# Attention 2: the causal mask of the transposed scores moves into spare rows of the row pickers, with a 64 by 64 product for the last 36 queries

## The chip, the cores and the metric

One Trainium2 chip, all 8 of its cores. The batch of 64 sequences is split into 8 per core; the cores run the same program on their own sequences and do not talk to each other. The metric is the device time of one launch in microseconds (us), that of the slowest core.

## What is computed

A block of an early-fusion transformer. 16 image tokens are embedded and put before 128 text tokens, so a sequence has 144 tokens of 256 features. Then follow a full (unmasked) attention with 16 heads, a causal latent attention with 16 heads, and a mixture of 8 experts with 2 chosen per token, beside one shared expert. The change lies in the causal attention, called attention 2 here:

```python
q = (x @ Wq).reshape(b, t, H, D).transpose(0, 2, 1, 3)
ckv = x @ Wkva
kv_latent, k_rope = (ckv[:, :, :R], ckv[:, :, R:])
kv = (kv_latent @ Wkvb).reshape(b, t, H, NOPE).transpose(0, 2, 1, 3)
...
q = jnp.concatenate([q_nope, _rope(q_rope)], axis=-1)
k = jnp.concatenate([kv, _rope(k_rope)], axis=-1)
v = jnp.concatenate([kv, jnp.zeros_like(k_rope)], axis=-1)
att = jnp.einsum('bhqd,bhkd->bhqk', q, k) / jnp.sqrt(jnp.float32(D))
mask = jnp.tril(jnp.ones((t, t), dtype=bool))
att = jnp.where(mask, att, jnp.float32(-jnp.inf))
att = jax.nn.softmax(att, axis=-1)
y = jnp.einsum('bhqk,bhkd->bhqd', att, v)
```

Here t = 144, H = 16, D = 64. Everything is float32, and the kernel keeps that precision by splitting numbers into high and low parts.

## The kernel before

The program is written by hand, engine by engine: the order in each engine's block in `build` is the order of its queue, and semaphores tie the engines together. It has a start (embedding, weights), a loop over 8 sequences for attention 1 (up to about 155 us), a loop over 8 sequences for attention 2 (about 155 to 313 us), and the experts (to the end). "Sequence s" below is a turn of the loop of attention 2, with s from 0 to 7. Each loop is software-pipelined: while turn s does the attention of sequence s, it also makes the norm of sequence s + 2, the projections of sequence s + 1, and the output projection of sequence s - 1.

Scores are made twice in attention 2. First with queries on partitions (`scores`, four groups G of four heads, 128 queries by 128 keys per head, and `scores_rem` for the last 16 queries of all heads, as two tiles of 128 rows by 144 keys), only to find each query's maximum: VectorE takes it (`maxima`, L1069; `maxima_rem`, L1075). The negated maxima are split into a high and a low bf16 part, 18 columns each, and turned by one product (`turn_max`, L929) into rows, which ScalarE copies to `nt` (`max_rows`, L1170): 36 rows of 128 that mean something, out of 128 partitions.

Then the scores are made again transposed, keys on partitions and queries along the free dimension (`scores_t`, four groups): the product of the keys' high part with the stacked queries (L939), that with the keys' low part (L940), and per head a product of `onehot` with `nt` (L944) that adds the row of that head's negated maxima to all keys. `onehot` is a row picker: 18 places, each with a one in the high and the low row of one head, the same for all 128 keys. ScalarE's exponential of this (`exps`, L1176) gives the probabilities, which are weighed with the values (`weigh`, L968 and L971, on tiles of 32 output columns of the array) and normalised at the end. `scores_t_rem` does the transposed scores of the last 16 queries (L954 to L959) and `exps_rem` their exponentials (L1184, L1185).

The causal mask is added by products as well: an identity times a table of 0 and -1e30 that is broadcast over the heads. Such a product opens each accumulation in `scores` (L901, 512 columns), `scores_rem` (L914, 288 columns) and `scores_t` (L938, 512 columns):

```python
pe.matmul(b, ident[:], spread(mask_main_t, 1, HPG), start=True, stop=False)
pe.matmul(b, roped_hi[p][:, GROUPS, 0:P], q, start=False, stop=False)
pe.matmul(b, roped_lo[p][:, GROUPS, 0:P], q, start=False, stop=False)
```

The order around the change, in turn s. TensorE: rope projection of s + 1 (L875), `weigh` of the second pair and `weigh_rem` (L985) of s - 1, `scores` and `scores_rem` of s with the other projection (L858) after the first group, `project_v` (L886), `project_out` of s - 1 (L996), `turn_max`, `scores_t` 0, `mean` (L837), `scores_t` 1 and 2, `var` of s + 2 (L845, which waits for GpSimd's sum of squares, L1204), `weigh` of the first pair, `scores_t` 3, `scores_t_rem`. ScalarE: the casts of the stacked queries to bf16 (`cast`, L1160), groups 0 and 1, `rope_raw` of s + 1 (L1141, L1142), the reciprocals of s - 1 (L1191, L1193), the other casts, `nope_high` of s + 1 (L1132, L1135), `max_rows`, the exponentials with the norm of s + 2 between them, `exps_rem`, and in turns 1 to 5 the high parts of the expert weights (L1582, L1583). In the last turn there is no next sequence, and the gate of the experts (L1408) stands after `scores_t` 0.

SyncE's queue stacks the queries of s + 1 with 16 DMAs (`stack`, L804: four slots of four transfers of 72 KB, on-chip to on-chip) into one of two buffers `b_stacks`. It starts when ScalarE has made the high part (L1135) and it ends with the slot of the low rope part; the first `cast` of the next turn waits for all 16.

The tables are loaded by GpSimd's queue in the loop of attention 1 (`load_tables`, L791 and L793), after VectorE has cleared all of `onehot` (`prepare`, L1240); TensorE waits for them before the first projection of attention 2.

Of the kernel before, what the change touches and what calls it, by code (L numbers as in the profile page):

```python
# [58 lines left out]
def spread(ap, axis, n):  # L59


    a = ap.unsqueeze(axis)
    shape = list(a.shape)
    shape[axis] = n
    return a.to_broadcast(shape)
# [645 lines left out]
def attention2(nc, ctx, sem, dram, ps, h, x2, shared, embed_sem, first_sem, raw_weights, seqs):  # L711
# [10 lines left out]
    ROWS = HEADS + 2  # L722
    ones_avg, eps, ident = shared.ones_avg, shared.eps, shared.ident
# [65 lines left out]
    def load_tables(pool):  # L789

        pool.dma_start(masks[:], dram["masks"]).then_inc(sem["tables"], 16)  # L791
        pool.wait_ge(sem["const"], CONST)
        pool.dma_start(onehot[0:2 * ROWS], dram["onehot2"]).then_inc(sem["tables"], 16)  # L793

# [113 lines left out]
    def scores_rem(pe, s, p):  # L908

        pe.wait_ge(sem["cast"], (GROUPS + 1) * (s + 1))  # L910
        need(pe, sem["ou"], PAIRS * (s - 1) + 1)
        b = ps[:, 2, :]
        keys = roped_b[p][:, GROUPS, :], keys_b[p][:]
        pe.matmul(b[:, 0:2 * T], ident[:], spread(mask_rem, 1, 2), start=True, stop=False)  # L914
        for t in range(2):
            for i in range(2):
                mm = pe.matmul(b[:, t * T:(t + 1) * T], stack_rem[:, t * P:(t + 1) * P], keys[i], start=False,
                               stop=(t == 1 and i == 1))
        mm.then_inc(sem["s"], 1)
# [11 lines left out]
    def scores_t(pe, s, p, G, v_read=None):  # L931
# [6 lines left out]
        pe.matmul(b, ident[:], spread(mask_main_t, 1, HPG), start=True, stop=False)  # L938
        pe.matmul(b, roped_hi[p][:, GROUPS, 0:P], q, start=False, stop=False)  # L939
        pe.matmul(b, roped_lo[p][:, GROUPS, 0:P], q, start=False, stop=False)  # L940
        if G == 0:
            pe.wait_ge(sem["nt"], s + 1)
# [224 lines left out]
    def max_rows(act, s):  # L1167

        act.wait_ge(sem["nmt"], s + 1)
        act.activation(nt[:], ps[:, 7, 0:P], ACT.Copy).then_inc(sem["nt"], 1)  # L1170
# [64 lines left out]
    def prepare(dve):  # L1235

        dve.memset(ones[:], 1.0)
        dve.memset(nmax_parts[:], 0.0)
        dve.memset(prob_qq[:], 0.0)
        dve.memset(onehot[:], 0.0).then_inc(sem["const"], 1)  # L1240

    WEIGHTS, TABLES = 16 * 6, 16 * 2
# [481 lines left out]
def host_layouts(a):  # L1724
# [71 lines left out]
    f["onehot2"] = np.broadcast_to((row == place).astype(np.float32)[:, :, None], (2 * rows, rows, P))  # L1796
# [664 lines left out]
```

## Time and profile before

| | |
|---|---|
| median of 3 runs | 420.04 us |
| lowest and highest | 418.97 and 420.3 us |
| time of the profiled execution | 418.99 us |
| its span, first to last instruction, slowest core (core 3) | 417.2 us |
| spans of the other cores | 415.2 to 416.8 us |
| TensorE busy, matmuls and weight loads | 87% and 74% of the span |
| VectorE, ScalarE, GpSimd busy | 58%, 54%, 39% |

The span leaves 1.8 us of the profiled execution's time outside, before the first and after the last instruction. A busy share is an average over stages with different limits. TensorE's own busy time counts the pipeline's depth, so that two products in a row overlap in it; what a product adds to a row of products is read from the chain of waits, where each piece ends as the next begins. All rows of one core are those of core 3.

### The profile page before, as it was taken

What the parts mean: (1) busy time and instruction counts of PE and PEld (TensorE: products, weight loads), DVE (VectorE), ACT (ScalarE), POOL (GpSimd) and SP (SyncE); (2) the same over time, 40 slices, a digit from 0 to 9 for tenths busy, and PEclk for the clock granted to TensorE, in tenths of its full rate; (3) what the DMA queues carried; (4) which work ended last, traced back from release to release, by engine and by line L of the source; (5) the groups of instructions that cost most, each with busy time, mean ns of one, the idle gap of its engine ahead of it and who ended that gap; (6) DMA issues with size and microseconds to landing.
All of it is one profiled execution on the core that took longest, in us unless ns stands there. A gap on an engine that the chain in (4) does not pass through costs nothing.

```text
span 417.2 us, 9937 instructions; the slowest of 8 cores (415.2 to 417.2 us)
## 1 busy us (share of the span) xinstructions
PE 362.3 (87%) x3776; PEld 310.0 (74%) x3776; DVE 243.3 (58%) x679; ACT 226.2 (54%) x513; POOL 163.9 (39%) x193
## 2 busy tenths in 40 slices
PE   4477589888898788999999899998799999999996
PEld 4465467676675567878787778776678989998996
DVE  5163679888888828456575757563642443544433
ACT  1154166768756645567676767676554453343331
POOL 2255345565433516251715242433402633442331
PEclk9596599999999789999999999999989999999999
DMA  7968855644550222434333332313000000100101
GB/s 174 302 145 175 159 165 131 134 109 89 111 133 0 51 66 61 97 108 121 78 120 81 113 85 70 90 26 96 19 2 2 2 0 2 38 2 0 39 1 38
DMA packets 22527, 33.73 MB, mean 81 GB/s; under 512 B 5916, under 2 KB 14012, under 8 KB 22480
## 3 DMA queue, kind: packets, MB, share of 16 engines
q1 hardware_dynamic: 20896, 31.84, 30.0%
q0 software_dynamic: 864, 0.85, 1.6%
q8 instruction: 30, 0.49, 0.5%
q10 hardware_dynamic: 720, 0.41, 0.5%
q14 instruction: 17, 0.14, 0.1%
HBM read 18.54 MB, written 5.90 MB: 59 GB/s over the span
## 4 chain that ended last, share of the span: by engine, by line
PE 41%; issue 17%; DVE 14%; ACT 12%; POOL 12%; DMA 2%; ACTq 0%; POOLq 0%; DVEq 0%
PE psum L1433 10%; PE psum L1458 5%; PE psum L996 3%; DMA e_pos<-in_pos 2%; POOL b_roped_lo L1221 2%; PE psum L450 2%; ACT b_stack_b L1160 2%; PE psum L330 2%; DVE m_up L1476 1%; POOL a_rest L633 1%; POOL b_x L1210 1%; PE psum L875 1%; PE psum L968 1%; POOL a_part L639 1%; ACT b_rz L1191 1%
## 5 line engine op out<-in xcount | busy, mean ns | idle before, releaser
L1433 PE MATMUL psum<-m_xn,m_up 128*128 128x384 f32 x324 | 61.5, 339 | 0.0
L1433 PEld LDWEIGHTS psum<-m_xn,m_up 128*128 128x128 f32 x324 | 56.2, 188 | 0.9 <-issue 0.6
L1629 POOL TENSOR_TENSOR m_hidden<-m_hidden,m_hidden 128x384 fp32r<-128x384 f32 x26 | 26.9, 1034 | 57.8 <-ACT m_hidden L1608 57.8
L1608 ACT ACTIVATE m_hidden<-m_hidden 128x384 fp32r<-128x384 f32 x26 | 13.6, 525 | 46.8 <-DVE m_hidden L1544 41.0
L1541 DVE TENSOR_TENSOR m_gated<-psum,m_silu 128x384 f32<-128x384 f32 x23 | 12.8, 558 | 40.2 <-PE psum L1433 25.8
L1215 POOL TENSOR_TENSOR b_with_cos<-b_raw,b_rope_cos 128x720 f32<-128x720 f32 x8 | 13.7, 1714 | 56.2 <-ACT b_raw L1142 56.2
L1458 PE MATMUL psum<-m_hidden,m_down 128*128 128x384 f32 x156 | 31.2, 336 | 0.0
L592 ACT ACTIVATE a_prob<-psum 128x576 f32<-128x576 f32 x32 | 20.8, 649 | 14.6 <-PE psum L420 14.2
L330 PE MATMUL psum<-a_xn,a_wqk 128*128 128x144 f32 x128 | 22.9, 336 | 5.4 <-DVE a_xn L465 3.1
L1458 PEld LDWEIGHTS psum<-m_hidden,m_down 128*128 128x128 f32 x156 | 27.5, 188 | 0.0
L495 DVE TENSOR_REDUCE a_nmax<-psum 128x4 f32<-128x576 f32 x32 | 24.1, 754 | 3.7 <-PE psum L377 3.1
L330 PEld LDWEIGHTS psum<-a_xn,a_wqk 128*128 128x128 f32 x128 | 20.1, 225 | 7.0 <-issue 4.6
L1232 POOL TENSOR_TENSOR b_ot<-b_ouz,b_rz 128x576 f32<-128x576 f32 x8 | 14.7, 1843 | 26.1 <-ACT b_rz L1193 26.1
L1176 ACT ACTIVATE b_prob<-psum 128x512 f32<-128x512 f32 x32 | 18.9, 591 | 9.2 <-PE psum L944 9.2
L1069 DVE TENSOR_REDUCE b_nmax<-psum 128x4 f32<-128x512 f32 x32 | 21.2, 681 | 2.2 <-PE psum L904 2.1
L875 PE MATMUL psum<-b_xr,b_wq_rope 128*128 128x144 f32 x128 | 17.8, 292 | 2.6 <-DVE b_xr L1031 2.1
L633 POOL TENSOR_TENSOR a_rest<-a_qk,a_part 128x288 f32<-128x288 f32 x16 | 11.8, 738 | 20.8 <-ACT a_part L572 20.8
L1160 ACT ACTIVATE b_stack_b<-b_stacks 128x512 bf16<-128x512 f32 x32 | 18.2, 616 | 2.2 <-DMA b_stacks<-b_roped_lo 2.2
L939 PE MATMUL psum<-b_stacks,b_roped_hi 128*128 128x512 f32 x32 | 19.3, 603 | 0.0
L875 PEld LDWEIGHTS psum<-b_xr,b_wq_rope 128*128 128x128 f32 x128 | 16.1, 190 | 3.9 <-DVE b_xr L1031 3.2
L858 PE MATMUL psum<-b_xr,b_wq_nope 128*128 128x144 f32 x128 | 17.5, 290 | 1.2 <-ACT a_probrem L593 0.8
L1601 ACT ACTIVATE m_silu<-psum 128x384 f32<-128x384 f32 x27 | 13.1, 486 | 9.9 <-PE psum L1433 9.8
(249 smaller groups left out, 1002.0 us busy)
## 6 DMA issues: line engine op xcount, KB each, us to landing
a_stacks<-a_spill SPq DMA_DIRECT2D x48, 144.0 KB, 3.8
a_spill<-a_part SPq DMA_DIRECT2D x32, 144.0 KB, 2.8
b_stacks<-b_nope SPq DMA_DIRECT2D x64, 72.0 KB, 2.0
b_stacks<-b_roped_hi SPq DMA_DIRECT2D x32, 72.0 KB, 2.0
b_stacks<-b_roped_lo SPq DMA_DIRECT2D x32, 72.0 KB, 2.1
m_raw_up<-in_up SPq DMA_DIRECT2D x4, 512.0 KB, 4.5
m_raw_down<-in_down SPq DMA_DIRECT2D x4, 256.0 KB, 4.5
h<-in_txt SPq DMA_DIRECT2D x2, 448.0 KB, 7.3
```

The source lines that it names most:

```text
L330: mm = pe.matmul(ps[:, qk_bank(n, which), t * T:(t + 1) * T], wqk[:, k, 2 * which + t, :], xn[n % STAGES][:, k, :], start=(k == 0), stop=( ...
L495: dve.tensor_reduce(nmax[:, 0, HPG * g:HPG * g + HPG].rearrange("p (b j) -> p b j", b=2), two_heads(b).rearrange("p b (j k) -> p b j k", j ...
L592: act.activation(prob[g % 2][:].rearrange("p (b j) q -> p b (j q)", b=2), two_heads(b), ACT.Exp, scale=HD1 ** -0.5)
L858: mm = pe.matmul(ps[:, first_bank(n) + g // 2, (g % 2) * T:(g % 2 + 1) * T], wq_nope[:, k, g, :], xr[:, k, :], start=(k == 0), stop=(k == ...
L875: mm = pe.matmul(ps[:, first_bank(n) + g // 3, (g % 3) * T:(g % 3 + 1) * T], w, xr[:, k, :], start=(k == 0), stop=(k == DT - 1))
L939: pe.matmul(b, roped_hi[p][:, GROUPS, 0:P], q, start=False, stop=False)
L1069: dve.tensor_reduce(nmax[:, HPG * G:HPG * G + HPG], ps[:, G % 2, :].rearrange("p (m k) -> p m k", m=HPG), AX.X, ALU.max, negate=True).then ...
L1160: act.activation(stack_b[:, own, :], places(p)[:, own, 0:P].bitcast(F32), ACT.Copy).then_inc(sem["cast"], 1)
L1176: act.activation(prob_of(s, G)[:], ps[:, 4 + G % 2, :].rearrange("p (m q) -> p m q", m=HPG), ACT.Exp, scale=0.125).then_inc(sem["exp"], 1)
L1433: mm = pe.matmul(gu[b][w][:, 0:width], up_parts[a][:, i, k, w, :], xn_parts[p][x][:, k, :], start=(j == 0 and k == 0), stop=(j == 2 and k ...
L1458: mm = pe.matmul(y[t][:, 0:width], down_parts[a][:, i, t * P:(t + 1) * P], hidden_parts[b][x][:], start=(i == 0 and j == 0), stop=(i == AL ...
L1629: pool.tensor_tensor(hidden_parts[b][1][:], hidden[b][:], hidden_parts[b][0][:].bitcast(F32), ALU.subtract).then_inc(sem["lo"], 1)
```

## The change

`scores_t` no longer opens with the 512-column mask product. The rows 36 to 127 of `nt` and `onehot`, which held zeros, now carry a mask: row 36 + r of `nt` is -1e30 at query r and 0 elsewhere, and row 36 + r of the picker is 1 for all keys above r, so that the four L944 products, as they stand, also add -1e30 wherever the key is above the query, for the first 92 queries. For queries 92 to 127 only keys of the upper half can be above, and a product of 64 by 64 (the identity's lower right quarter as weights, 4 x 36 = 144 columns moving, output on partitions 64 to 127) adds their mask. It stands third, between the low part's product and the pickers.

`max_rows` writes 36 partitions of `nt` in place of 128. In `scores_rem` the mask product moves from first to last, and covers the 16 last keys alone: 2 x 16 columns in place of 288. The picker table comes whole from DRAM (128 rows in place of 36), with one more small table for `nt`: three DMAs of GpSimd's queue in place of two, and no clearing of `onehot` by VectorE and no wait for it. `scores` and `scores_t_rem` keep their mask products.

```diff
--- before.py
+++ after.py
@@ -720,6 +720,8 @@
     RT = HPG + 1
     CONST, PROBS = 1, 3
     ROWS = HEADS + 2
+    SPARE = 2 * ROWS
+    LATER = P - SPARE
     ones_avg, eps, ident = shared.ones_avg, shared.eps, shared.ident
     waited = sb("b_waited", [1, 1])
     stacks = [sb(f"b_stacks{i}", [P, HEADS * T], F32R) for i in range(2)]
@@ -788,9 +790,8 @@
 
     def load_tables(pool):
 
-        pool.dma_start(masks[:], dram["masks"]).then_inc(sem["tables"], 16)
-        pool.wait_ge(sem["const"], CONST)
-        pool.dma_start(onehot[0:2 * ROWS], dram["onehot2"]).then_inc(sem["tables"], 16)
+        for dst, name in ((masks[:], "masks"), (onehot[:], "row_of"), (nt[SPARE:], "hidden_from")):
+            pool.dma_start(dst, dram[name]).then_inc(sem["tables"], 16)
 
     def stack(sp, n, q):
 
@@ -911,11 +912,12 @@
         need(pe, sem["ou"], PAIRS * (s - 1) + 1)
         b = ps[:, 2, :]
         keys = roped_b[p][:, GROUPS, :], keys_b[p][:]
-        pe.matmul(b[:, 0:2 * T], ident[:], spread(mask_rem, 1, 2), start=True, stop=False)
         for t in range(2):
             for i in range(2):
-                mm = pe.matmul(b[:, t * T:(t + 1) * T], stack_rem[:, t * P:(t + 1) * P], keys[i], start=False,
-                               stop=(t == 1 and i == 1))
+                pe.matmul(b[:, t * T:(t + 1) * T], stack_rem[:, t * P:(t + 1) * P], keys[i], start=(t == 0 and i == 0),
+                          stop=False, skip_group_check=True)
+        mm = pe.matmul(b[:, 0:2 * T].rearrange("p (t k) -> p t k", t=2)[:, :, P:], ident[:], spread(mask_rem[:, P:], 1, 2),
+                       start=False, stop=True, skip_group_check=True)
         mm.then_inc(sem["s"], 1)
 
     def turn_max(pe, s, n_var):
@@ -935,9 +937,11 @@
         need(pe, sem["exp"], GROUPS * s + G - 1)
         b = ps[:, 4 + G % 2, :]
         q = places(p)[:, HPG * G:HPG * G + HPG, 0:P]
-        pe.matmul(b, ident[:], spread(mask_main_t, 1, HPG), start=True, stop=False)
-        pe.matmul(b, roped_hi[p][:, GROUPS, 0:P], q, start=False, stop=False)
+        half = slice(P // 2, P)
+        pe.matmul(b, roped_hi[p][:, GROUPS, 0:P], q, start=True, stop=False)
         pe.matmul(b, roped_lo[p][:, GROUPS, 0:P], q, start=False, stop=False)
+        pe.matmul(b[half].rearrange("p (m q) -> p m q", m=HPG)[:, :, LATER:], ident[half, half],
+                  spread(mask_main_t[half, LATER:], 1, HPG), start=False, stop=False)
         if G == 0:
             pe.wait_ge(sem["nt"], s + 1)
         for m in members:
@@ -1167,7 +1171,7 @@
     def max_rows(act, s):
 
         act.wait_ge(sem["nmt"], s + 1)
-        act.activation(nt[:], ps[:, 7, 0:P], ACT.Copy).then_inc(sem["nt"], 1)
+        act.activation(nt[0:SPARE], ps[0:SPARE, 7, 0:P], ACT.Copy).then_inc(sem["nt"], 1)
 
     def exps(act, s, G):
 
@@ -1236,10 +1240,9 @@
 
         dve.memset(ones[:], 1.0)
         dve.memset(nmax_parts[:], 0.0)
-        dve.memset(prob_qq[:], 0.0)
-        dve.memset(onehot[:], 0.0).then_inc(sem["const"], 1)
-
-    WEIGHTS, TABLES = 16 * 6, 16 * 2
+        dve.memset(prob_qq[:], 0.0).then_inc(sem["const"], 1)
+
+    WEIGHTS, TABLES = 16 * 6, 16 * 3
 
     stage = Parts()
     stage.load_weights, stage.load_tables, stage.stack, stage.mean = (
@@ -1793,7 +1796,12 @@
     f["masks"] = masks
     rows = HEADS + 2
     row, place = np.arange(2 * rows)[:, None] % rows, np.arange(rows)[None, :]
-    f["onehot2"] = np.broadcast_to((row == place).astype(np.float32)[:, :, None], (2 * rows, rows, P))
+    row_of = np.zeros((P, rows, P), np.float32)
+    row_of[:2 * rows] = (row == place)[:, :, None]
+    first = np.arange(P - 2 * rows)
+    row_of[2 * rows:, :HEADS] = (np.arange(P)[None, :] > first[:, None])[:, None]
+    f["row_of"] = row_of
+    f["hidden_from"] = np.where(first[:, None] == np.arange(P)[None, :], np.float32(NEG), np.float32(0))
     f["ident"] = np.eye(P, dtype=np.float32)
     rows = np.arange(P)[:, None]
     f["quadrant"] = (rows // Q == np.arange(HPG)).astype(np.float32)
```

The order on TensorE, in a turn in the middle of attention 2, from `scores_t` 2 through `var` and the first pair of `weigh` to `scores_t` 3. The names are the products' output, then moving operand and weights (or the reverse); ident is the identity. Before:

```order
L938 MATMUL psum<-b_masks,ident 128x512
L939 MATMUL psum<-b_stacks,b_roped_hi 128x512
L940 MATMUL psum<-b_stacks,b_roped_lo 128x512
L944 MATMUL psum<-b_nt,b_onehot 128x128 x4
L845 MATMUL psum<-b_sqs,ones_avg 128x144
L968 MATMUL psum<-b_prob,b_v 32x128 x4
L971 MATMUL psum<-b_prob,b_ones 32x128 x4
L968 MATMUL psum<-b_prob,b_v 32x128 x4
L971 MATMUL psum<-b_prob,b_ones 32x128 x4
L938 MATMUL psum<-b_masks,ident 128x512
L939 MATMUL psum<-b_stacks,b_roped_hi 128x512
L940 MATMUL psum<-b_stacks,b_roped_lo 128x512
```

and with the change:

```order
L941 MATMUL psum<-b_stacks,b_roped_hi 128x512
L942 MATMUL psum<-b_stacks,b_roped_lo 128x512
L943 MATMUL psum<-b_masks,ident 64x4x36
L948 MATMUL psum<-b_nt,b_onehot 128x128 x4
L846 MATMUL psum<-b_sqs,ones_avg 128x144
L972 MATMUL psum<-b_prob,b_v 32x128 x4
L975 MATMUL psum<-b_prob,b_ones 32x128 x4
L972 MATMUL psum<-b_prob,b_v 32x128 x4
L975 MATMUL psum<-b_prob,b_ones 32x128 x4
L941 MATMUL psum<-b_stacks,b_roped_hi 128x512
L942 MATMUL psum<-b_stacks,b_roped_lo 128x512
L943 MATMUL psum<-b_masks,ident 64x4x36
```

The 512-column product at the head of each group is gone, and a product with 64 rows of weights and 4 x 36 columns stands between the low part (L942) and the pickers (L948).

The same engine in the same turn, from the last products of `scores` 3 through `scores_rem` to `project_v` and `project_out`. Before:

```order
L904 MATMUL psum<-b_roped_b,b_stack_b 128x128
L904 MATMUL psum<-b_keys_b,b_stack_b 128x128
L914 MATMUL psum<-b_masks,ident 128x288
L917 MATMUL psum<-b_roped_b,b_stack_rem 128x144
L917 MATMUL psum<-b_keys_b,b_stack_rem 128x144
L917 MATMUL psum<-b_roped_b,b_stack_rem 128x144
L917 MATMUL psum<-b_keys_b,b_stack_rem 128x144
L886 MATMUL psum<-ident_f,b_raw 128x32 x2
L996 MATMUL psum<-b_ot,b_wo 128x144 x8
```

and with the change:

```order
L905 MATMUL psum<-b_roped_b,b_stack_b 128x128
L905 MATMUL psum<-b_keys_b,b_stack_b 128x128
L917 MATMUL psum<-b_roped_b,b_stack_rem 128x144
L917 MATMUL psum<-b_keys_b,b_stack_rem 128x144
L917 MATMUL psum<-b_roped_b,b_stack_rem 128x144
L917 MATMUL psum<-b_keys_b,b_stack_rem 128x144
L919 MATMUL psum<-b_masks,ident 128x2x16
L887 MATMUL psum<-ident_f,b_raw 128x32 x2
L1000 MATMUL psum<-b_ot,b_wo 128x144 x8
```

The mask product is now behind the four products of `scores_rem`, with 2 x 16 columns in place of 288.

## Rows read from the trace of the kernel before

**Rows 1.** Chain of waits, turn 5: start us, us, what (with how many)

```profile
269.14 0.36 PE psum L968 x8
269.49 0.22 PE psum L971 x8
...
270.15 0.32 PE psum L938
...
271.17 0.17 PE psum L954
271.34 0.12 PE psum L955
```

**Rows 2.** Timeline of ScalarE: the first casts of turns 2, 3, 4, 6

```profile
193.30 1.14 ACT L1160 ACTIVATE b_stack_b<-b_stacks 128x512 bf16<-128x512 f32 x2
...
213.47 1.14 ACT L1160 ACTIVATE b_stack_b<-b_stacks 128x512 bf16<-128x512 f32 x2
...
234.10 1.15 ACT L1160 ACTIVATE b_stack_b<-b_stacks 128x512 bf16<-128x512 f32 x2 [0.34 <-DMA b_stacks<-b_roped_lo]
...
274.75 1.15 ACT L1160 ACTIVATE b_stack_b<-b_stacks 128x512 bf16<-128x512 f32 x2 [0.86 <-DMA b_stacks<-b_roped_lo]
```

**Rows 3.** Waits, 155 to 315 us: total us, times, longest us

```profile
ACT b_stack_b L1160 <- DMA b_stacks<-b_roped_lo: 2.2, 3, 1.0
...
PEld psum L886 <- DVE b_nope L1039: 1.5, 5, 0.3
```

**Rows 4.** Timeline of SyncE's queue: the last slots for turns 2, 3 and 6

```profile
188.80 2.43 SPq L804 DMA_DIRECT2D b_stacks<-b_roped_lo  x4
...
209.46 2.44 SPq L804 DMA_DIRECT2D b_stacks<-b_roped_lo  x4
...
269.74 3.50 SPq L804 DMA_DIRECT2D b_stacks<-b_roped_lo  x4
```

**Rows 5.** Timeline of TensorE, turn 3: idle before, and its releaser

```profile
227.66 0.51 PE L845 MATMUL psum<-b_sqs,ones_avg 128*128 128x144 f32 x2 [0.37 <-POOL b_sqs L1204]
```

**Rows 6.** Chain of waits, turn 0: start us, us, what

```profile
162.41 0.12 PE psum L914
162.54 0.25 PE psum L917 x4
...
166.65 0.22 PE psum L938
...
167.57 0.32 PE psum L845 x2
```

**Rows 7.** Chain of waits, the last turn (7)

```profile
306.70 0.43 PE psum L938
```

**Rows 8.** Chain of waits, attention 1: products on tiles of 32 columns

```profile
71.56 0.18 PE psum L420 x4
71.74 0.07 PE psum L377 x4
```

**Rows 9.** Timeline of GpSimd: the table load and what follows

```profile
44.89 0.59 POOL L793 DMA_DIRECT2D b_onehot<-in_onehot  x1
52.18 0.66 POOL L615 TENSOR_TENSOR a_sq<-a_xc 128x288 f32<-128x288 f32 x1 [6.70 <-DVE a_xc L458]
```

**Rows 10.** DMA issues: KB each, us to landing

```profile
b_onehot<-in_onehot POOLq DMA_DIRECT2D x1, 162.0 KB, 8.0
```

**Rows 11.** Windows: us, busy of each engine (count), granted clock, DMA share, GB/s

```profile
58.00:62.00 4.00, 3.96 (x56) 3.10 (x54) 3.15 (x8) 3.63 (x11) 2.21 (x4) 1.00 0.01 3
...
306.00:309.00 3.00, 3.00 (x14) 2.00 (x13) 2.01 (x11) 1.33 (x3) 0.27 (x1) 0.57 0.00 0
```

**Rows 12.** Line L875: duration min/median/max in ns, first and last start us

```profile
L875 PE MATMUL psum<-b_xr,b_wq_rope x128: 286/286/390, 122.1 to 274.4; 128*128 128x144 f32 x128
```

**Rows 13.** Timeline of VectorE at the start

```profile
6.31 1.02 DVE L1240 MEMSET b_onehot<- 128x1152 uint32 x1 [0.19 <-issue]
...
11.32 0.61 DVE L124 SCALAR_TENSOR_TENSOR h<-psum,e_bias,e_pos 128x128 f32<-128x128 f32 x2 [3.99 <-DMA e_pos<-in_pos]
```

## The prediction

> **What bounds the kernel now.** I read the chain of waits first, then, for attention 2, the timelines of ScalarE, SyncE and TensorE around the places where the chain changes engine. TensorE's busy share invites the belief that any product taken away is time won. The middle turns of attention 2 (1 to 5, (274.75 - 193.30) / 4 = 20.4 us each [rows 2]) say otherwise. Two loops run side by side in them and meet at ScalarE's first cast. One is the stacking: 16 transfers of SyncE's queue, which depend on ScalarE's high part and on nothing TensorE does late in a turn. The other is the chain with TensorE in it: output projection, residual, GpSimd's squares, `var`, `weigh`, `scores_t` 3, `scores_t_rem`, then ScalarE's last exponentials. In turn 6 the last slot is issued by 269.74 + 3.50 = 273.24 us and the cast starts at 274.75, so the landing takes 1.51 us more, and ScalarE had been idle for 0.86 us: the stacking is later there [rows 2, 4]. Turn 4 waits 0.34 us in the same way. With the same 1.51 us the transfers for turn 2 are in at 192.74 and those for turn 3 at 213.41, the casts start at 193.30 and 213.47: the TensorE chain is later by 0.56 and 0.06 us. Only three casts of all wait for the transfers [rows 3]: those of turns 4 and 6, and the first turn's next (turn 1), by the remaining 1.0 us; turns 5 and 7 do not, or hardly.
>
> Within a turn, `scores_t` 1 and 2 have room: `var` behind them waits 0.37 us for GpSimd [rows 5], and group 0 stands in the same stretch. So of the four mask products of a middle turn, only that of group 3 is on a path that matters. Turn 0 differs: there the chain runs straight through groups 0 to 2 into `var` without a wait [rows 6], and through `scores_rem` ahead of them. Turn 1's delay at the cast does not absorb this, since from there the chain runs on through `project_rope` on TensorE. The last turn has nothing beside it, and all four groups are on the path [rows 7]. In all, 3 + 6 + 4 = 13 of 32 products can count.
>
> **The change part by part.** All prices are for TensorE in a row of products, from the chain.
>
> *Removed:* a mask product of 512 columns, 0.22 us [rows 6].
>
> *Added, the product itself:* 4 x 36 = 144 columns. Four products of 144 bf16 columns take 0.25 us [rows 6], so 0.06.
>
> *Added, the way in and out of a smaller tile.* No 64 by 64 product is in the trace. The nearest rows are those with tiles of 32 columns. The four L420 products, the first on such tiles after full ones, take 0.18 us, and the four L377 behind them, already in that shape, 0.07 [rows 8]: 0.11 to get in. L968 after a full product takes 0.36, L971 behind it 0.22: 0.14 to get in [rows 1]. The full product L938 that follows L971 takes 0.32 [rows 1] where it takes 0.22 among full ones: 0.10 to get out. I take 0.11 + 0.10 = 0.21. The bounds are 0, if a tile of half the array can be entered while the last product runs, and 0.14 + 0.10 = 0.24. I stay with the rows' value, since what makes these products late seems to be weights that are not loaded ahead, which a tile of 64 shares with one of 32. By the Trainium skill's page TensorE: Matmul & The Clock Gate, in its Part 2, weights for the background buffer are pulled ahead of running products; held to be true here too, the way in and out is free and the sum is that of rival A below. By its page TensorEngine Tiling (Array Packing), section Key Properties, a change of tiling mode drains the engine, and the sum stays as here. The rows for tiles of 32 columns go with the second.
>
> *Added, hidden cover lost.* The keys' high part (L939) now follows a product of 128 or 144 columns in place of one of 512, under which its weights were loaded. L954 has the same kind of weights behind a 128-column product and takes 0.17, L955, of the same 256 columns behind L954, 0.12 [rows 1]: 0.05 more. Bounds 0 and 0.10, twice this.
>
> Per group: -0.22 + 0.06 + 0.21 + 0.05 = **+0.10 us**, with ends -0.16 (all covered) and +0.18.
>
> *`scores_rem`:* 288 columns go (0.12, L914 [rows 6]), 32 come (0.06 x 32 / 144, say 0.02): -0.10 in turn 0. In the middle turns `project_v` behind it waits for VectorE in five turns, 0.3 us each [rows 3], so 0 there. In the last turn the maxima on VectorE follow `scores_rem`; I take 0, with -0.10 as the other bound.
>
> *`max_rows`* on 36 partitions: the copy has as many elements per partition as before, 0.
>
> *Table load:* GpSimd issues one DMA more (0.59 us) and is then idle for 6.70 us [rows 9]. The picker table grows from 162 KB to 576 KB. It took 8.0 us to land [rows 10]; at that rate it would take 28 us, to 73 us, and the first product that waits for it starts at 122.1 [rows 12]. Other transfers would be pushed back by it, but the DMA engines stand empty from 58 to 62 us [rows 11], at 0.01 of their time, so that what was pushed back runs then. Without that cover it could cost the whole of such a stretch, 4 us. I take 0.
>
> *The clearing on VectorE* (1.02 us) goes, where the engine then waits 3.99 us for a transfer [rows 13]: 0.
>
> **The sum.** Turn 0: 3 x 0.10 - 0.10 = +0.20. Turns 1, 2, 4 and 6: +0.10 each, as the cast that follows (of turns 2, 3, 5, 7) is not waiting for the transfers. Turns 3 and 5: 0, the next casts have 0.34 and 0.86 us to spare. Last turn: 4 x 0.10 = +0.40. Together +1.0 us. The profiled execution took 418.99 us, 1.05 us under the median; it would become 420.0, and the median 420.04 becomes **421.0 us** (+0.24%).
>
> **Rivals.**
>
> A. *The smaller tile costs nothing to enter or leave.* Per group -0.22 + 0.06 + 0.05 = -0.11. Turn 0: -0.43; turn 1: -0.11; turn 2: -0.06, then the transfers bind; turns 3 to 5: 0; turn 6: -0.11; last: -0.44. About -1.15 us, 418.9. If the high part's weights are hidden too (-0.16), -1.6 us, 418.4. For it: the two products beside it read other operands, and only 64 columns of weights are new. Against it: rows 1 and 8.
>
> B. *TensorE's clock, slower.* The granted clock of the last turn was 0.57 between 306 and 309 us [rows 11], so most of it at the lower level of 1.2 GHz, and L938 took 0.43 there in place of 0.22 [rows 7]. In that stretch 3 x (1 - 0.57) x 2 = 2.6 us ran at half speed, and cost half of it, 1.3. The change takes 368 columns from each group, so TensorE is less active ahead of the last turn. If the slowest core spends one more such stretch at the low level, the time is 421.0 + 1.3 = 422.3. It decides from the point where one more core or stretch in turns 5 to 7 shows a granted clock under 1. Against it: that is one stretch of 3 us, at the last turn, and the change leaves the products' number as it is.
>
> C. *The table load collides.* The bigger picker table delays the stacks of attention 1 by up to the length of that stretch, 421.0 + 4 = 425. Against it: those 4 us are empty [rows 11].
>
> D. *It all drowns in waits.* If turn 0 and the last turn wait for other engines more than the chain says, the change is worth 0 to 0.3 us either way: 420.0.
>
> **Chances.** Forecast 0.50, A 0.28, B 0.10, C 0.03, D 0.09. A measurement of this kernel can tell about 0.3% (1.26 us) from no change. The forecast lies near the upper bound of that: with 0.13 per group in place of 0.10 it is passed, so I give 0.19 of its 0.50 to slower. A reaches the lower bound only with its deeper value and good luck in the noise: 0.16 of 0.28, and 0.01 of D. Faster 0.17, slower 0.19 + 0.10 + 0.03 = 0.32, the same 0.51. The range takes in most of A and B: 418.6 to 422.5.
>
> **What would show it.** Right: the 64 by 64 product takes about 0.17 us in the chain and the picker product behind it some 0.16 in place of 0.06; each group is 0.10 us longer in the chain; `var` in the middle turns still waits for GpSimd, by 0.1 rather than 0.37 us; the period of the middle turns stays near 20.4 us; the last turn is longer by 0.4. Wrong: the pickers follow at once behind the small product (A), or a granted clock below 1 in more windows (B), or SyncE's queue and the a_stacks landings of attention 1 later by over 1 us (C). The step I trust least is the price of the 64 by 64 tile.

## The result, and the profile after

The changed kernel is slower. Its median beside the four runs of before (419.69 us) is 424.27 us (422.5 to 425.36), a ratio of 1.0108 with a 95% interval of 1.0077 to 1.0139. It was measured twice more in the experiments, with 9 and 12 runs, each time beside the kernel before on the same chip: 1.0065 (1.0029 to 1.0100) and 1.0049 (1.0034 to 1.0065). So the loss is real and the first four runs show its upper side; 0.5 to 0.7% is the better estimate, some 2.0 to 2.7 us. The forecast was +0.24%. Runs in which some cores of the chip kept a lower clock for long, and which took some per cent longer, are left out of every time and ratio here.

```profile
span 420.7 us, 9937 instructions; the slowest of 8 cores (414.7 to 420.7 us)
```

The page's first line already differs from that of before in a way that matters: the cores now lie 6.0 us apart, where they lay 2.0 us apart. The profiled execution took 422.50 us.

The chain of waits on the slowest core (core 2) in turn 5 answers to [rows 1]. Columns: start us, us, what.

```profile
273.63 0.22 PE psum L972 x8
273.85 0.22 PE psum L975 x8
274.07 0.43 PE psum L941
274.50 0.23 PE psum L942
274.73 0.18 PE psum L943
274.91 0.33 PE psum L948 x4
```

The 64 by 64 product (L943) takes 0.18 us, of which its 144 columns are 0.06: 0.12 to get in. Its weights are not loaded ahead: on core 0, in the last turn before its clock falls, the load for the low part (L942) begins at 303.05 us and that product at 303.30, while the small product and its load (L943) both begin at 303.62. The four pickers (L948) take 0.33 where they took 0.24 in the same chain of before: 0.09 to get out. The high part (L941) takes 0.43 at the head of this group, behind the products on tiles of 32 columns.

The same chain in the last turn, group 2, first on core 2 and then on core 0 of the same execution; it answers to [rows 7].

```profile
310.90 0.29 PE psum L941
311.19 0.23 PE psum L942
311.41 0.18 PE psum L943
311.59 0.33 PE psum L948 x4
```

```profile
307.89 0.53 PE psum L941
308.42 0.43 PE psum L942
308.85 0.26 PE psum L943
309.11 0.54 PE psum L948 x4
```

At full clock the group takes 1.03 us, against 0.92 before (a mask product of 0.22, 0.23 and 0.23 for the two parts, 0.24 for the pickers). At the lower of the two levels of the granted clock (1.2 GHz) it takes 1.76. How many cores ran at that level in the last turn is seen in windows from 300 to 315 us, one row per core (0 to 7); the number behind the five busy times and their counts is the granted clock.

```profile
300.00:315.00 15.00, 14.07 (x124) 9.90 (x127) 7.29 (x27) 5.12 (x11) 3.57 (x3) 0.77 0.01 1
...
300.00:315.00 15.00, 14.08 (x178) 10.78 (x178) 8.41 (x29) 7.02 (x14) 3.68 (x4) 1.00 0.01 2
...
300.00:315.00 15.00, 13.11 (x136) 9.71 (x136) 9.25 (x28) 7.45 (x16) 5.97 (x4) 1.00 0.00 1
...
300.00:315.00 15.00, 14.07 (x181) 10.78 (x179) 8.97 (x30) 6.51 (x13) 3.88 (x3) 1.00 0.01 2
...
300.00:315.00 15.00, 14.08 (x174) 10.30 (x175) 8.78 (x29) 5.47 (x11) 4.41 (x3) 0.89 0.01 1
...
300.00:315.00 15.00, 13.55 (x171) 9.94 (x170) 6.97 (x27) 8.47 (x16) 3.28 (x3) 1.00 0.01 2
...
300.00:315.00 15.00, 14.07 (x178) 10.80 (x178) 8.40 (x29) 7.05 (x14) 3.70 (x4) 1.00 0.01 2
...
300.00:315.00 15.00, 14.07 (x175) 10.44 (x173) 7.80 (x27) 7.63 (x15) 3.67 (x3) 1.00 0.01 2
```

Core 0 has 0.77: 0.23 x 15 x 2 = 6.9 us at the lower level. Core 4 has 0.89, 3.3 us. The narrower windows of core 0 show where it lies, and that TensorE (the first busy time) did not stand still in it:

```profile
303.00:306.00 3.00, 3.00 (x21) 2.55 (x20) 0.18 (x1) 1.60 (x3) 0.36 (x1) 0.79 0.03 5
306.00:309.00 3.00, 3.00 (x11) 1.47 (x10) 2.25 (x13) 0.69 (x2) 0.64 (x1) 0.50 0.00 0
309.00:312.00 3.00, 3.00 (x35) 1.85 (x38) 0.00 (x0) 1.50 (x3) 0.00 (x0) 0.57 0.00 0
```

In the kernel before the same 15 us of its eight cores show two with 0.89 (cores 3 and 5, the first of them below) and none with less:

```profile
300.00:315.00 15.00, 14.14 (x173) 10.84 (x172) 8.43 (x29) 6.17 (x13) 3.34 (x3) 0.89 0.01 2
```

Read in the timelines from the first cast of turn 7 to the experts' first product, the last turn takes 17.8 us on a core of before that keeps its clock and 19.4 on one with 0.89. With the change it takes 18.4 us, 19.9 (core 4) and 21.4 (core 0).

The rest of the profile is as it was. The table load and the idle GpSimd behind it, from GpSimd's timeline, and the DMA issues (KB, us to landing) answer to [rows 9, 10]:

```profile
46.37 0.60 POOL L794 DMA_DIRECT2D b_onehot<-in_row_of  x1
...
53.66 0.66 POOL L615 TENSOR_TENSOR a_sq<-a_xc 128x288 f32<-128x288 f32 x1 [6.14 <-DVE a_xc L458]
```

```profile
b_onehot<-in_row_of POOLq DMA_DIRECT2D x1, 576.0 KB, 8.8
b_nt<-in_hidden_from POOLq DMA_DIRECT2D x1, 23.0 KB, 10.0
```

3.6 times the bytes land in 8.8 us, not in the 28 that the old rate would give. In turn 3 `var` no longer waits for GpSimd by an amount that the timeline marks (rows 5 had 0.37 us):

```profile
231.90 0.51 PE L846 MATMUL psum<-b_sqs,ones_avg 128*128 128x144 f32 x2
```

and the waits of ScalarE's first cast for the transfers, answering to [rows 3], sum to 2.0 us in 2 times:

```profile
ACT b_stack_b L1164 <- DMA b_stacks<-b_roped_lo: 2.0, 2, 1.4
```

Core 2, the slowest of this execution, has no lower clock in the last turn. It is late from the start: the centring of its third sequence in attention 1 begins at 32.2 us where the other cores have 28.1 to 29.3, before any changed transfer is issued. A delay of this kind is seen without the change's tables too: in the trace of e7 below, which loads the tables as before, one core begins its last turn at 301.2 us and the others at 295.9 to 297.8. So the slowest core here was picked partly by a delay that is probably not the change's; that is one more reason not to read the loss off this one execution.

### The profile page after: what moved, and what is told of

Read it like the earlier page. It is cut to its first block, busy times and chain, and to the rows that moved or that the text cites. A ratio compares the mean times of both kernels' runs of the same rounds, so it can differ in the third digit from the quotient of the medians.

```text
span 420.7 us, 9937 instructions; the slowest of 8 cores (414.7 to 420.7 us)
## 1 busy us (share of the span) xinstructions
PE 364.9 (87%) x3776; PEld 308.5 (73%) x3776; DVE 242.5 (58%) x678; ACT 226.4 (54%) x513; POOL 164.7 (39%) x194
## 4 chain that ended last, share of the span: by engine, by line
PE 39%; issue 19%; DVE 14%; ACT 13%; POOL 12%; DMA 2%; ACTq 0%; POOLq 0%; DVEq 0%
PE psum L1436 10%; PE psum L1461 5%; PE psum L1000 3%; DMA e_pos<-in_pos 2%; POOL b_roped_lo L1225 2%; ACT b_stack_b L1164 2%; PE psum L450 2%; PE psum L330 2%; DVE m_up L1479 1%; POOL a_rest L633 1%; POOL b_x L1214 1%; ACT b_rz L1195 1%; POOL a_part L639 1%; DVE b_nope L1043 1%; PE psum L941 1%
## 5 line engine op out<-in xcount | busy, mean ns | idle before, releaser
L330 PE MATMUL psum<-a_xn,a_wqk 128*128 128x144 f32 x128 | 21.9, 326 | 5.4 <-DVE a_xn L465 3.1
L330 PEld LDWEIGHTS psum<-a_xn,a_wqk 128*128 128x128 f32 x128 | 19.4, 220 | 7.0 <-issue 4.6
L876 PE MATMUL psum<-b_xr,b_wq_rope 128*128 128x144 f32 x128 | 17.8, 292 | 1.8 <-DVE b_xr L1035 1.3
L1164 ACT ACTIVATE b_stack_b<-b_stacks 128x512 bf16<-128x512 f32 x32 | 18.2, 617 | 2.0 <-DMA b_stacks<-b_roped_lo 2.0
L1000 PE MATMUL psum<-b_ot,b_wo 128*128 128x144 f32 x128 | 17.7, 291 | 0.5 <-POOL b_ot L1236 0.5
```

What stands on the lines that cost most here:

```text
L330: mm = pe.matmul(ps[:, qk_bank(n, which), t * T:(t + 1) * T], wqk[:, k, 2 * which + t, :], xn[n % STAGES][:, k, :], start=(k == 0), stop=( ...
L876: mm = pe.matmul(ps[:, first_bank(n) + g // 3, (g % 3) * T:(g % 3 + 1) * T], w, xr[:, k, :], start=(k == 0), stop=(k == DT - 1))
L1000: mm = pe.matmul(ps[:, 6, t * T:(t + 1) * T], wo[:, G, t * P:(t + 1) * P], ot[:, G, :], start=(G == 0), stop=(G == GROUPS - 1))
L1164: act.activation(stack_b[:, own, :], places(p)[:, own, 0:P].bitcast(F32), ACT.Copy).then_inc(sem["cast"], 1)
```

## Experiments

To see more than the one slowest core, the spans and the granted clocks of all eight cores in every run are averaged; "mean span" is that, against the kernel before on the same chip (standard error 0.13 to 0.21 us). "Time at the lower level" is 2 x (1 - mean clock) x span, averaged in the same way; before it is 28 us, most of it in the first 60 us. A difference of it between two kernels has a standard error of 0.6 to 1.0 us.

| | ratio (95% interval) | mean span, us | slowest core, us | mean clock (before) |
|---|---|---|---|---|
| e1 tables alone | 1.0004 (0.9977 to 1.0031) | +0.1 | -0.3 | 0.9657 (0.9663) |
| e2 products alone | 1.0072 (1.0044 to 1.0100) | +1.8 | +2.6 | 0.9638 (0.9663) |
| e3 full tile | 1.0009 (0.9986 to 1.0031) | +0.2 | +0.1 | 0.9661 (0.9663) |
| e4 the change | 1.0065 (1.0029 to 1.0100) | +1.4 | +2.3 | 0.9639 (0.9663) |
| e5 small tile, not in last turn | 0.9999 (0.9980 to 1.0018) | +0.2 | -0.1 | 0.9671 (0.9663) |
| e6 small tile in last turn only | 1.0029 (1.0004 to 1.0053) | +1.4 | +1.1 | 0.9641 (0.9663) |
| e7 small tile beside the old product | 1.0080 (1.0055 to 1.0104) | +3.1 | +3.2 | 0.9667 (0.9663) |
| e8 short mask of scores_rem alone | 0.9976 (0.9948 to 1.0003) | -0.3 | -0.5 | 0.9659 (0.9663) |
| e9 64 rows, 128 columns | 1.0034 (1.0014 to 1.0054) | +1.6 | +1.5 | 0.9643 (0.9662) |
| e10 128 rows, 64 columns | 1.0067 (1.0044 to 1.0090) | +1.8 | +3.1 | 0.9642 (0.9662) |
| e11 full tile, first in group | 0.9991 (0.9971 to 1.0010) | 0.0 | -0.4 | 0.9657 (0.9662) |
| e12 change, last turn filled | 1.0027 (1.0005 to 1.0049) | +1.7 | +1.7 | 0.9654 (0.9662) |
| e13 change, full tile in last turn | 1.0016 (0.9998 to 1.0035) | +0.3 | +0.6 | 0.9656 (0.9665) |
| e14 the change | 1.0049 (1.0034 to 1.0065) | +1.8 | +2.0 | 0.9634 (0.9665) |
| e15 as e6 | 1.0031 (1.0012 to 1.0050) | +0.9 | +1.4 | 0.9660 (0.9665) |

e1 to e4 ran on one chip, e5 to e8 on a second, e9 to e15 on a third.

**First: which part, and what a full tile would do.** e1 takes the change's table load, without the clearing, and its copy of 36 rows, with zeros in the spare rows and the products of before:

```diff
-        pool.dma_start(masks[:], dram["masks"]).then_inc(sem["tables"], 16)
-        pool.wait_ge(sem["const"], CONST)
-        pool.dma_start(onehot[0:2 * ROWS], dram["onehot2"]).then_inc(sem["tables"], 16)
+        for dst, name in ((masks[:], "masks"), (onehot[:], "row_of"), (nt[SPARE:], "hidden_from")):
+            pool.dma_start(dst, dram[name]).then_inc(sem["tables"], 16)
...
```

> The larger picker table (576 KB), the third table, no clearing on VectorE and the 36-row copy, but the products of the kernel before; the spare rows hold zeros, so the result is the same. T1 (the change costs by its products on TensorE, +0.11 us a group): 1.000, within 0.1% of the kernel before, spans of the cores as before (415 to 417.5 us). T2 (the larger load disturbs the transfers of attention 1 on some cores): 1.007 to 1.010, with single cores over 420 us. T3 (the change's measured +1.1% is mostly chance in the start of single cores): 1.000.

1.0004: the tables cost nothing that can be measured, and rival C falls.

e2 is its counterpart: both product edits of the change, with `load_tables`, `prepare` and the 128-row copy of before. It leaves out the causal mask of the first 128 by 128 scores, as its table is zero; number and shape of the products are the change's.

> The products of the change (64 by 64 mask product third, short mask product last in scores_rem), with the tables loaded as before, 36 rows, and the clearing. The causal mask of the first 128 by 128 scores is left out (its table is zero), number and shape of the products stay. T1: 1.003 (13 groups of +0.11 us) up to 1.010 if the slower core is made by TensorE's clock in the last turn. T2: 1.003 and no single core over 420 us. T3: 1.003.

1.0072: the products hold the loss.

e3 is the change with one operand wider:

```diff
-        pe.matmul(b[half].rearrange("p (m q) -> p m q", m=HPG)[:, :, LATER:], ident[half, half],
-                  spread(mask_main_t[half, LATER:], 1, HPG), start=False, stop=False)
+        pe.matmul(b.rearrange("p (m q) -> p m q", m=HPG)[:, :, LATER:], ident[:], spread(mask_main_t[:, LATER:], 1, HPG),
+                  start=False, stop=False)
```

> The change, but the mask product of the last 36 queries takes the whole identity (128 by 128, 4 x 36 columns) and so needs no smaller tile; the result is the same. T1: per group -0.22 + 0.06 + 0.05 = -0.11 us, so 1.1 us less than the kernel before: 0.997. T2: the table load is still there, so 1.004 to 1.008. T3: 0.997.

1.0009, not the 0.997 that the path count gave. On cores that keep their clock its last turn takes 17.5 us, 0.30 less than before (0.44 expected), so there the products do most of what they should; the other 0.7 us expected from the turns before did not come. In them the first cast waits longer for the transfers (1.3 us against 1.1 at turn 1, and 1.4 against 0.9 at turn 6, means over the cores). But the loss of the change is gone: it hangs on the smaller tile, not on the mask in the spare rows.

e4 is the change again.

> The change as it is, beside the other three on one chip. T1 and T2: 1.008 to 1.013 again. T3: 1.002 to 1.005, with the slowest core due to its start.

It repeats at 1.0065. That all of it was chance is out.

**Second: which turn.** e5 and e6 choose between the two forms by the turn, with the tables of the change and `scores_rem` of before. Under the condition stand the three products of the change, under `else` those of before. The edit of e5 against the change; e6 has `s == seqs - 1` in the condition:

```diff
+        if s < seqs - 1:
...
+        else:
+            pe.matmul(b, ident[:], spread(mask_main_t, 1, HPG), start=True, stop=False)
+            pe.matmul(b, roped_hi[p][:, GROUPS, 0:P], q, start=False, stop=False)
+            pe.matmul(b, roped_lo[p][:, GROUPS, 0:P], q, start=False, stop=False)
```

> Turns 0 to 6 of attention 2 with the products of the change (64 by 64), the last turn with the 512-column mask product; full tables; scores_rem as before. T5 (the cost lies in the last turn: its four groups, and TensorE's lower clock there): 1.000 to 1.002, mean granted clock of all cores 0.966 as before, last turn 17.8 us at full clock. T6 (the cost lies in the turns with stacking, where it moves the transfers): 1.004 to 1.006.

> The reverse: only the last turn has the 64 by 64 products, turns 0 to 6 the 512-column ones; full tables; scores_rem as before. T5: 1.005 to 1.007, last turn 18.3 us at full clock and more cores with a stretch at the lower clock in it, mean granted clock 0.964. T6: 1.001 (0.5 us), mean clock 0.966.

28 of the 32 groups with the smaller tile cost nothing that can be told (0.9999); the four of the last turn cost 0.3%, less than the 0.5 to 0.7% expected. The windows of e6 from 300 to 315 us, one row per core as above:

```profile
300.00:315.00 15.00, 14.13 (x174) 10.38 (x172) 8.81 (x30) 5.46 (x11) 3.96 (x3) 0.89 0.01 1
...
300.00:315.00 15.00, 14.14 (x174) 10.40 (x173) 8.85 (x30) 5.46 (x11) 3.93 (x3) 0.89 0.00 1
...
300.00:315.00 15.00, 14.14 (x115) 9.90 (x114) 7.70 (x23) 4.50 (x10) 5.14 (x4) 0.77 0.00 1
...
300.00:315.00 15.00, 14.19 (x176) 10.57 (x175) 7.71 (x27) 7.74 (x15) 3.90 (x4) 1.00 0.01 2
...
300.00:315.00 15.00, 14.14 (x171) 10.19 (x171) 8.56 (x29) 5.70 (x12) 3.49 (x3) 0.89 0.00 1
...
300.00:315.00 15.00, 14.08 (x110) 9.81 (x111) 7.29 (x22) 5.00 (x11) 5.72 (x4) 0.77 0.00 1
...
300.00:315.00 15.00, 14.14 (x120) 9.94 (x121) 7.65 (x27) 4.91 (x10) 3.80 (x3) 0.77 0.01 1
...
300.00:315.00 15.00, 14.14 (x181) 10.83 (x179) 8.84 (x29) 6.60 (x13) 3.77 (x3) 1.00 0.01 2
```

Six of eight cores are at the lower level for a part of the last turn, three of them for 6.9 us. At full clock the turn takes 18.2 to 18.4 us, 0.5 over before; the mean span is up by 1.4. This is the trace with the most such cores: the same kernel again (e15) has three of eight, in an execution of 426.8 us with one late core.

e7 keeps the old product and adds the small one behind the low part:

```diff
         pe.matmul(b, roped_lo[p][:, GROUPS, 0:P], q, start=False, stop=False)
+        pe.matmul(b[half].rearrange("p (m q) -> p m q", m=HPG)[:, :, LATER:], ident[half, half],
+                  spread(mask_main_t[half, LATER:], 1, HPG), start=False, stop=False)
```

> The kernel before with the 64 by 64 product of the change added in every group of scores_t, the 512-column product kept (it adds its mask once more, the result is the same). Per group +0.06 + 0.21 = +0.27 us. If what counts is time on TensorE: last turn 17.8 + 1.1 = 18.9 us at full clock, 1.006 to 1.009. If the change's loss is made by TensorE being less active (fewer columns), the mean granted clock stays at 0.966 here; if by the changes of tile, it falls to 0.964 as with the change.

The chain of its last turn, group 1:

```profile
311.64 0.23 PE psum L940
311.87 0.23 PE psum L941
312.10 0.23 PE psum L942
312.33 0.18 PE psum L944
312.50 0.33 PE psum L949 x4
```

1.0080, a last turn of 18.9 us on seven cores and 18.7 on one, and not one core at the lower level in it. With as many changes of tile as the change, but the 512 columns kept, the mean clock is as before (0.9667). Here the loss is time on TensorE alone, 0.27 us a group.

e8 has only the `scores_rem` edit of the diff.

> The kernel before with only scores_rem changed (mask product last, 2 x 16 columns in place of 288). 0.10 us less on TensorE in a place that counts in turn 0 at most: 1.000, mean clock 0.966.

0.9976 with an interval that reaches past 1: no loss, perhaps 0.3 us gained.

**Third: the clock, the tile's shape, a better place.** e12 is the change with the form of e7 in the last turn alone, so 0.22 us more work on TensorE in four groups:

```diff
+        if s == seqs - 1:
+            pe.matmul(b, ident[:], spread(mask_main_t, 1, HPG), start=True, stop=False)
...
```

> The change, and in the last turn alone the 512-column mask product once more in front of each group (the result is the same): 0.22 us more work on TensorE in each of four groups. T7 (the change costs because TensorE, with the short product and its gaps, falls to the lower clock in the last turn): the last turn 18.9 us on all or nearly all cores, mean granted clock back at 0.966, and the time no longer than the change's in spite of the added work: 1.004 to 1.006. T8 (the lower clock there is chance and the loss is time on TensorE): 0.5 us longer than the change, 1.008 to 1.012, clock 0.964.

1.0027. With work added the kernel is not slower than the change (1.0065, 1.0049, 1.0108), the clock is at 0.9654, between the two, and in the trace two cores of eight are at 0.89 and none below; the other six take 18.7 to 18.9 us for the turn. T8, time on TensorE alone, is out: it asked for 1.008 or more, and for half a microsecond over the change's mean span on the same chip, which is +1.8 (e14) beside e12's +1.7. For T7 it speaks in part: what the fuller turn gives back in clock it costs in columns. It does not show a gain, as the intervals of e12 and e14 overlap (1.0005 to 1.0049 and 1.0034 to 1.0065), and that the difference lies in cores with a doubled stretch is not shown.

e11 puts the last 36 queries' mask first, as a full tile, and lets it open the accumulation:

```diff
+        pe.matmul(b.rearrange("p (m q) -> p m q", m=HPG)[:, :, LATER:], ident[:], spread(mask_main_t[:, LATER:], 1, HPG),
+                  start=True, stop=False, skip_group_check=True)
+        pe.matmul(b, roped_hi[p][:, GROUPS, 0:P], q, start=False, stop=False, skip_group_check=True)
...
```

> The change, with the last 36 queries' mask as a full 128 by 128 product of 4 x 36 columns that stands first in the group and opens the accumulation, so that the high part's weights load under it. Per group -0.22 + 0.06 = -0.16 us; the last turn 17.85 - 0.64 = 17.2 us at full clock. The turns before give nothing (transfers). 0.998 to 1.000; if it is right that fewer columns without a change of tile leave the clock alone, mean clock 0.966.

Its chain in turn 0, group 2:

```profile
167.17 0.06 PE psum L940
167.23 0.28 PE psum L942
167.51 0.23 PE psum L943
167.74 0.24 PE psum L947 x4
```

0.81 us a group, the least of all forms, and 17.4 us for the last turn, 0.45 less than before. The small product hides little: the high part takes 0.28 behind it, where it takes 0.23 or 0.24 behind one of 512 columns; presumably its weights need more cover than 0.06 us. 0.9991 (0.9971 to 1.0010): the best form of this idea cannot be told from the kernel before.

e9 takes `ident[half, :]` (64 rows, 128 columns of weights), e10 `ident[:, half]` (128 rows, 64 columns).

> The change with a tile of 64 rows and all 128 columns of weights (lower half of the identity) in place of 64 by 64; the result is the same. If any smaller tile has to be entered and left: group as with the change, last turn 18.4 us at full clock, 1.003 to 1.010. If only a tile with fewer columns costs: small product 0.06 us in the chain, last turn 17.5 us as with the full tile, 1.000.

> The change with a tile of 128 rows and 64 columns of weights (right half of the identity); the result is the same. If the number of columns makes the tile expensive: last turn 18.4 us at full clock and 1.003 to 1.010; if the number of rows does: 17.5 us and 1.000. The clock tells whether the 64 rows matter for the lower level: 0.964 if they don't.

The chain of e9 in turn 0, group 2:

```profile
168.01 0.23 PE psum L942
168.24 0.17 PE psum L943
168.41 0.33 PE psum L948 x4
```

Either half is as expensive as both: 0.17 or 0.18 for the product and 0.33 for the pickers in both kernels, and 1.0034 and 1.0067 (the latter from 5 runs).

**Fourth: does the last turn hold all of it?** e13 is the change with e3's product in the last turn only; e14 is the change and e15 is e6, for the same chip.

> The change, but in the last turn alone the mask product has the whole identity (128 by 128, 4 x 36 columns), so that 28 of 32 groups are as in the change. If the last turn holds the whole loss: 0.999 to 1.002, last turn 17.5 us at full clock, mean granted clock 0.966. If the other turns hold a good part: 1.003 or more.

> The change as it is, on the same chip: 1.005 to 1.011, mean clock 0.964, mean span of all cores 1.4 us over the kernel before.

> The 64 by 64 products in the last turn only, on the same chip. If the last turn holds the whole loss: within 0.2% of the change as measured beside it. If the other turns hold a good part: 0.3% or more below the change.

1.0016, 1.0049, 1.0031. Changing four groups of 32 takes away two thirds of the loss, and those four alone make nearly two thirds of it. The others hold some 0.1 to 0.2%; e5's interval allows that. In e13's trace, without the small tile in the last turn, three of eight cores are at the lower level there all the same, one for twice as long, and its mean clock is 0.9656, not the 0.966 expected.

Over all traces, a core was at the lower level within the last turn in 23 of 64 cases where that turn had the smaller tile without the old product (the change, e2, e4, e6, e9, e10, e14, e15), seven of them for twice as long, and in 10 of 64 where it had not (before, e1, e3, e5, e7, e8, e11, e13), one of them for twice as long. Ten of the 23 are from e6 and e10; the four traces with the change's own products (the change, e2, e4, e14) have 9 of 32, which by itself cannot be told from 10 of 64.

## Why the prediction was wrong

*The prices per group were right.* In 0.06, in and out 0.21, cover lost 0.05, together +0.10; measured 0.18 + 0.09 - 0.06 for the columns = 0.21 in and out, 0.06 for the high part (0.29 in place of 0.23), and 1.03 against 0.92 us: +0.11. At group 3, behind the value products, it is 1.17 against 1.02: +0.15. The last turn at full clock is longer by 0.55 us, forecast 0.40.

By the Trainium skill's page TensorEngine Tiling (Array Packing), section Key Properties, changing the tiling mode drains TensorE. The traces agree in the cost: 0.21 us for the way in and out, for 64 by 64 as for half the rows or half the columns alone.

*The middle turns did less than forecast.* The prediction gave turn 0 +0.20 and turns 1, 2, 4 and 6 +0.10 each, 0.60 us. e5 has 0.9999, and its mean span +0.2 us. From the first cast of turn 0 to that of turn 7 the mean core takes 140.0 to 140.2 us in the traces of before, e1 and e8 and 140.2 to 140.5 in those with the change's products, some 0.2 more where 0.60 was forecast. The first cast's waiting takes the rest up, also at turn 1, where the prediction had said that it does not: at turn 1 it falls from 1.1 us to 0.8, at turn 6 from 0.9 to 0.5 or 0.6 (means over the cores of the change's traces). e3 is the same from the other side. Two of the stated terms, turn 0 carried in full and a whole +0.10 at every turn that did not wait, were too large. So the products alone come to 0.2 + 0.55 us, less than the forecast's 1.0, and cannot be the reason that the result is above it.

*The step that failed is the clock: the sum had no term for it.* As rival B the mechanism was there, with its place (the last turn) and nearly its price: one stretch costs 19.9 - 18.4 = 1.5 us, forecast 1.3, from a window of 3 us that cut it short (0.11 x 15 x 2 = 3.3 us). But it had a chance of 0.10 as an accident that comes or not, on the argument that the change leaves the number of products alone. It is instead a frequency that belongs to the last turn on every core, about one core in six before, and that the small tile raises: the kernels with it in the last turn and without the old product spend 1.7 to 2.7 us more at the lower level than before (e2, e4, e6, e9, e10, e14; e15, the same kernel as e6, only 0.5), all others between 0.7 us less and 0.8 us more. This is worth half of it where TensorE sets the pace, for the change (e4, e14) up to 1.0 to 1.3 us. With the 0.55 us of the last turn that would be 1.6 to 1.9 us for a mean core, measured +1.4 and +1.8.

The traces place a smaller part of it. The last turn takes 18.7 to 18.9 us on the mean core with the change's products (the change, e2, e4, e14) and 18.0 to 18.2 without (before, e1, e5, e8): 0.8 us, of which the clock is some 0.25. Over all eight kernels with the small tile there it is 1.0 us, the clock some 0.45. Behind the last turn nothing is lost: from the experts' first product to the end every kernel takes 102.9 to 103.0 us on the mean core. So the clock's share of a mean core's loss lies between a quarter and one and a quarter microseconds; one trace of each kernel does not tell it more closely.

*And the metric is the slowest of eight.* The forecast added costs on one traced core. The slowest core is up by 2.3 and 2.0 us, the mean core by 1.4 and 1.8. A core with a stretch is 1.5 us later, one with a doubled stretch 3.0, and the slowest core is likely to be among them. The range's upper end, 422.5, stood 1.8 us under the first median; by the two repeats the median would be 422.8 and 422.1, about at that end. The first measurement's +4.6 us is more than either repeat; what of it belongs to that chip or to a late start like core 2's was not settled.

*Rival A fell* (the way in and out is not free), *C fell* (e1), *D is half true*: the turns before the last drown most of their cost in the wait for the transfers.

What in the last turn brings the clock down is not settled, but the traces' granted clock narrows it. TensorE has not stood idle for long before it falls: its longest waits from the turn's first cast on are 0.9 us, the last of them for VectorE just before `scores_t` 0 (0.86 us on core 3 of before, 0.93 on core 0 of the change). Then come group 0, the gate's twelve products of 8 columns each, and group 1. In the ten cases without the small tile the fall comes 9.6 to 10.3 us after the turn's first cast, at the gate's products or right behind them; in the 23 with it, 9.6 to 11.1 us, so through group 1 too. And of those 23 the seven that begin within 10.2 us last 6.8 us, the other sixteen 3.4; in the ten only the earliest lasts 6.8. In these traces the smaller tile thus widens the span of time in which a stretch can begin, and apparently that in which it comes out doubled.

Which property of the products does this is suggested only. The mean clock over all runs is as before, within its error, with the full tile (e3, e11, e13) and with the small tile beside the old product (e7, e12), and lower with the small tile in place of the old product (e2, e4, e6, e9, e10, e14). That points to the two together, neither the change of tile nor the shorter product by itself. No run filled the wait for VectorE or moved the gate's products.

## What to carry to other kernels

A product on a part of the array costs the way in and out of that tile, here 0.21 us, over three times its own 144 columns; a full tile with zeros in it is cheaper when the neighbours are full. Count what a saved product frees against the loop that runs beside it, here the transfers, before counting it as time. An edit of 0.1 us a group can cost TensorE's clock as well, and with eight cores the slowest one is likely to collect it: look at the granted clock of every core in the places on the path, in several executions, and give a shift of that frequency its own term in the sum.

## What the hardware showed that was not expected

Half of the rows alone is as dear to enter as half of the columns: 0.17 to 0.18 us for a product of 144 columns and 0.33 for the four behind it, against 0.06 and 0.24. The bigger table, 576 KB in place of 162, landed in 8.8 us in place of 8.0, on another core and beside the same traffic. And the mean granted clock over all cores and runs is 0.9634 to 0.9643 in six kernels with the small tile in place of the old product in the last turn, and 0.9654 to 0.9671 in all others, though four groups of products in 418 us make the difference (e15, the same kernel as e6, is the exception with 0.9660).
